# A new order of work at the start of cross attention, and probabilities moved by two queues, in a decoder layer

**Profile.** How to read it: one execution, slowest core, us unless ns; L and a number is a source line. 1 busy time by engine, 2 the same in 40 slices (tenths; PEclk the granted TensorE clock), 3 DMA queues, 4 the chain that set the end, 5 groups by cost and what they waited for, 6 DMA issues and landing times. The chain is left out here.

```text
span 1014.6 us, 20871 instructions
## 1 busy us (share of the span) xinstructions
PE 797.2 (79%) x6707; PEld 599.4 (59%) x6707; DVE 690.0 (68%) x1543; ACT 480.8 (47%) x927; POOL 413.3 (41%) x672
## 2 busy tenths in 40 slices
PE   4999999999999857999999999999732100019994
PEld 2677677766767544777777777777521000019883
DVE  4888788888887555777888888887536740007773
ACT  3755565556555314666665666666315300004441
POOL 5311231123110144565445555432212147746775
PEclk9999999999999878999999999999955555559997
DMA  4900000000000254100000001000002001123331
GB/s 132 204 23 11 10 10 21 10 10 10 10 1 1 53 89 78 42 13 22 22 21 21 21 22 40 10 0 2 1 11 89 1 27 54 53 69 84 104 103 39
DMA packets 49574, 39.17 MB, mean 39 GB/s; under 512 B 7778, under 2 KB 42980, under 8 KB 49264
## 3 DMA queue, kind: packets, MB, share of 16 engines
q1 hardware_dynamic: 44912, 29.83, 12.7%
q0 software_dynamic: 4320, 8.53, 2.5%
q10 hardware_dynamic: 288, 0.13, 0.1%
HBM read 20.69 MB, written 13.78 MB: 34 GB/s over the span
## 5 line engine op out<-in xcount | busy, mean ns | idle before, releaser
L903 DVE TENSOR_REDUCE self_mx<-self_sc 128x16 f32<-128x1024 f32 x64 | 78.4, 1225 | 30.4 <-PE self_sc L501 29.9
L377 POOL TENSOR_SCALAR kx<-self_kt,gmask,bkg 128x512 f32<-128x512 f32 x32 | 24.3, 768 | 172.2 <-ACT self_kt L746 172.2
L1213 PE MATMUL bank<-consts,e_xn 128*128 128x128 f32 x71 | 20.6, 289 | 93.7 <-DVE e_xn L1397 93.7
L794 ACT ACTIVATE cross_pts<-cross_pt 128x512 f32<-128x512 f32 x128 | 69.0, 589 | 49.2 <-PE cross_pt L516 49.1
L794 ACT ACTIVATE self_pts<-self_pt 128x512 f32<-128x512 f32 x128 | 68.9, 590 | 42.8 <-PE self_pt L516 42.4
L1397 DVE TENSOR_SCALAR e_xn<-row 128x128 f32<-128x128 f32 x71 | 26.0, 366 | 86.5 <-DMA row<-sorted_rows 86.0
L903 DVE TENSOR_REDUCE cross_mx<-cross_sc 128x16 f32<-128x1024 f32 x64 | 78.4, 1225 | 9.5 <-PE cross_sc L501 5.5
L1169 POOL DMA_INDIRECT out_dram<-orow,row x71 | 69.9, 985 | 32.7 <-DVE orow L1404 17.7
L910 DVE TENSOR_TENSOR self_sh<-self_sc,self_mx 128x1024 f32<-128x1024 f32 x64 | 78.4, 1225 | 6.9
L910 DVE TENSOR_TENSOR cross_sh<-cross_sc,cross_mx 128x1024 f32<-128x1024 f32 x64 | 78.2, 1222 | 4.7
L1164 POOL DMA_INDIRECT sorted_rows<-rows,slots x64 | 61.6, 962 | 46.4 <-DVE slots L1384 27.2
(11 more groups left out here) (269 smaller groups left out, 1964.3 us busy)
## 6 DMA issues: line engine op xcount, KB each, us to landing
sorted_rows<-pad SPq DMA_DIRECT2D x1, 4686.0 KB, 24.8
row<-sorted_rows SPq DMA_DIRECT2D x71, 66.0 KB, 1.9
self_xin<-x_tiles_dram SPq DMA_DIRECT2D x16, 256.0 KB, 2.8
cross_xin<-x_rows_dram SPq DMA_DIRECT2D x16, 256.0 KB, 2.8
ctxt<-ctx SPq DMA_DIRECT2D x62, 64.0 KB, 2.4
cross_ct<-ctx_turned_dram SPq DMA_DIRECT2D x11, 256.0 KB, 2.8
w<-w_dram SPq DMA_DIRECT2D x2, 1024.0 KB, 6.4
early<-ctx_turned_dram SPq DMA_DIRECT2D x5, 256.0 KB, 8.0
```

The lines of the kernel that those rows point to most:

```text
L377: nc.gpsimd.tensor_scalar(m.kx[:, fu, :, g, :], keys_of(f).rearrange("p (b k) -> p b k", b=UB), m.gmask[:, g:g + 1], m.bkg[:, n_att, g:g + ...
L794: nc.scalar.activation(pts[:, c % 2, jj, :, :], pt[:, jj, :, :], ACT.Exp).then_inc(exp_ready, 1)
L903: nc.vector.tensor_reduce(mx[:, c % 2, :], scores_of(c), AX.X, ALU.max).then_inc(max_ready, 1)
L1213: nc.tensor.transpose(px[n % 2], xn[:, n % 2, :], m.ident[:, :]).then_inc(xt_ready, 1)
```

**Starting point.**

| what | value |
|---|---|
| time, median of 3 (lowest to highest) | 1014.83 us (1014.55 to 1016.18) |
| the profiled execution: time, span | 1016.38 us, 1014.6 us |
| busy share of the span: PE, DVE, ACT, POOL | 79%, 68%, 47%, 41% |
| POOL, 4 tiles of one unit normalised (L368, at 370.22) | 1.74 us |
| DVE, 4 tiles of the first unit normalised (L969) | 3.24 us |
| POOL, context of one unit copied (L401) | 0.61 us |

**Task.**

```python
# x: (128, 64, 128)   ctx: (128, 64, 128)   16 heads of 8, 8 experts
x = x + self_attention(layernorm(x))                  # with a time bias
x = x + cross_attention(layernorm(x), ctx, ctx, mask)
x = x + ffn(layernorm(x))

def ffn(x):                                           # T = 8192 tokens, E = 8
    probs = softmax(x @ Wg)
    _, top_idx = top_k(probs.T, T // E)               # each expert's 1024 best tokens
    masked = where(selected, probs.T, -inf)
    tok2exp = where(assigned, argmax(masked, 0), argmax(probs.T, 0))
    return sum_e(where(tok2exp == e, weight, 0) * (gelu(x @ W1[e]) @ W2[e]))
```

**Patch.** In the prologue of the cross block the products and the normalisation of the first unit come ahead of the projections of the later contexts; the first unit's normalisation is shared between GpSimd (tiles 0 and 1) and VectorE (tiles 2 and 3); ScalarE expands all key groups of the first unit; the context and the input bias of the third unit are handled by GpSimd in the prologue, ahead of the second unit's normalisation. In the routing block four of the eight probability transfers are issued by ScalarE.

```diff
             def cross_unit(su, u):
-                if live(i, UNITS):
+                if live(i, UNITS) and not (known(i) and i == 2):
                     move_ctx(i)
                     wait_apart(pool, x_loaded[u], loads_done(su, 1))
                     nc.gpsimd.tensor_tensor(xin[:, u, :, :], xin[:, u, :, :], bo_tiles(0), ALU.add).then_inc(x_biased, 1)
+                if live(i, UNITS):
                     normalize_x(i, u)
...
                 move_ctx(0)
                 bias_x(0, 0)
-                spread_k(0, 0)
+                move_ctx(1)
                 pool.wait_ge(moments_ready, UT)
...
                 nc.gpsimd.tensor_tensor(rstd[:, :], veps[:, :], m.minus_half[:, :], ALU.pow).then_inc(rstd0_ready, 1)
-                move_ctx(1)
+                pool.wait_ge(rstd0_ready, 2)
+                for t in (0, 1):
+                    nc.gpsimd.tensor_scalar(xn[:, t, :], xin[:, 0, t, :], moments[:, t, 0:1], rstd[:, t:t + 1], ALU.subtract, ALU.mult)\
+                        .then_inc(xn_ready, 1)
                 bias_x(1, 1)
                 bias_x1(0, 0)
+                move_ctx(2)
+                wait_apart(pool, x_loaded[0], 32)
+                nc.gpsimd.tensor_tensor(xin[:, 0, :, :], xin[:, 0, :, :], bo_tiles(0), ALU.add).then_inc(x_biased, 1)
                 normalize_x(1, 1)
                 bias_x1(1, 1)
...
                 project_early(1)
-                project_early(2)
                 pe.wait_ge(v_ready, 2)
                 project_y(0, job)
+                project_early(2)
                 project_early(3)
-                project_early(4)
+                project_y(1, pv[:, :, :].rearrange("p g n -> p (g n)"))
                 pe.wait_ge(k_copied, 1)
                 pe.wait_ge(xn_ready, UT)
                 turn_tiles(turned_bank(0), xn, xt_ready)
-                project_y(1, pv[:, :, :].rearrange("p g n -> p (g n)"))
+                project_early_k(4)
                 pe.wait_ge(x1_ready, 1)
                 project_q(0)
+                project_early_v(4)
...
                 copy_k(0)
+                spread_k(0, 0, range(G))
                 copy_early(1)
                 copy_early(2)
-                spread_k(0, 0, range(G))
                 copy_early(3)
-                copy_early(4)
                 copy_x(0)
                 spread_q(0, 0, (0, 1))
+                copy_early(4)
...
-                for t in range(UT):
+                for t in (2, 3):
                     nc.vector.tensor_scalar(xn[:, t, :], xin[:, 0, t, :], moments[:, t, 0:1], rstd[:, t:t + 1], ALU.subtract, ALU.mult)\
                         .then_inc(xn_ready, 1)
...
                 keep_v(1)
-                keep_v(2)
                 add_y(0, job[:, :])
                 measure_first(0)
+                keep_v(2)
+                normalize_first()
                 keep_v(3)
-                normalize_first()
+                add_y(1, pv[:, :, :].rearrange("p g n -> p (g n)"))
+                measure_first(1)
+                spread_first_q()
                 keep_v(4)
-                add_y(1, pv[:, :, :].rearrange("p g n -> p (g n)"))
-                spread_first_q()
-                measure_first(1)
...
+        def move_probs(eng, experts):
+
+            for e in experts:
+                eng.dma_start(prx[16 * e:16 * e + 16, :], pr[:, e, :]).then_inc(probs_moved, 16)
...
             sp.wait_ge(probs_done, 1)
-            for e in range(E):
-                sp.dma_start(prx[16 * e:16 * e + 16, :], pr[:, e, :]).then_inc(probs_moved, 16)
+            move_probs(sp, range(0, E, 2))
...
             nc.scalar.activation(lg[:, :, :], lg[:, :, :], ACT.Exp).then_inc(exp_ready, 1)
+            act.wait_ge(probs_done, 1)
+            move_probs(act, range(1, E, 2))
```

More of the change, by code:

```diff
@@ L670, in unit, with early_bank, project_early_k, project_early_v @@
                         project_k(f, fu, n)
-            def project_early(f):
[L674 to L677, removed]
-                for t in range(UT):
-                    last = nc.tensor.matmul(banks[1][:, P * t:P * t + P], keys_in(f, 0)[:, P * t:P * t + P], wv, start=True, stop=True)
-                last.then_inc(v_done, 1)
+            def early_bank(f, jj):
+                return sc[(f - 1) % 2][:, jj, :, :, :].rearrange("p g b k -> p (g b k)")
+            def project_early_k(f):
+                wait(pe, k_copied, f - 1 if f > 2 else 0)
+                nc.tensor.matmul(early_bank(f, 0), wk, keys_in(f, 0), start=True, stop=True).then_inc(k_done, 1)
+            def project_early_v(f):
+                wait(pe, v_kept, f - 2)
+                for t in range(UT):
+                    last = nc.tensor.matmul(early_bank(f, 1)[:, P * t:P * t + P], keys_in(f, 0)[:, P * t:P * t + P], wv, start=True, stop=True)
+                last.then_inc(v_done, 1)
+            def project_early(f):
+                project_early_k(f)
+                project_early_v(f)
             def project_y(i, out):
@@ L716, in spread_k @@
                 for g in groups:
+                    if cross and known(f) and f == 0 and g in POOL_GROUPS:
+                        nc.scalar.activation(m.kx[:, fu, :, g, :], kt[:, :].rearrange("p (b k) -> p b k", b=UB), ACT.Identity,
+                                             bias=m.bkg[:, n_att, g:g + 1], scale=m.gmask[:, g:g + 1]).then_inc(k_ready_by_pool, 1)
                     if g not in POOL_GROUPS:
```

**Outcome.** About level: a run takes 0.32% less time than it did.

The changed kernel took 1011.82 us (median of 8 runs, 1010.45 to 1013.0), the kernel before 1014.63 us in its 8 runs beside it. The ratio is 0.9968 with a 95% interval of 0.9957 to 0.9979: between 2.1 and 4.4 us faster. The profiled execution of the changed kernel took 1013.0 us and spans 1011.2 us.

A forecast was written before the change was run, and what follows sets the result against it. The prediction took the fourth unit's input load, queued behind 48 context transfers on SyncE, as the cross entry's floor, and serial probability transfers as the search's limit. 1014.83 - 1.3 - 2.2 = 1011.3 us, range 1009.4 to 1013.3.

The forecast's parts named there:

- the mechanism: Search: eight probability transfers issue at 0.64 us each; four per queue start the last issue about 2.5 us earlier, counted 2.2.
- That the entry's gain would run into the fourth unit's load: Cross entry: first shift some 9 us earlier, but nearly all won ahead of 399.90 becomes longer waiting before the fourth unit's sum.
- some 7 us more on this case: Cross entry, against the forecast's reading: if the fourth load were not the floor, some 7 us more would go.
- That 1.3 us would pass through: Cross entry: SyncE starts the 48 context transfers earlier, at most 1.5 us, counted as 1.3 us.
- The product: Cross entry: the product moves from 353.67 to the second context's projection's place at 351.92, 1.75 us earlier.
- GpSimd's part: Cross entry: GpSimd has two tiles of normalisation, 0.87 us (half of 1.74), where it had a 0.61 us copy.
- The releaser: Cross entry: SyncE's 48 issues wait for the first unit's biased rows on GpSimd, at 359.83.
- The feared slowing of the two engines by each other: Cross entry: tiles on two engines slow each other, biased rows 0.3 us later; part of the 1016.6 us case; slower 0.04.
- The delay of ScalarE's Sign: Search: ScalarE's issues delay Sign, which has slack; in the 1016.6 us case it costs 1.5 us beyond the transfers' gain.

**Why the prediction came out as it did.**

The main cause of the measured 2.8 us (1014.63 to 1011.82 us) is the search's start: the probabilities are moved by four transfers on each of two queues instead of eight on one. With that alone the kernel took 1012.45 us, 2.0 us less (1.0 to 2.9), and in the profiles of the kernel before and the changed one the stretch from the routing block's first transfer to the first reading of the moved data went from 11.13 to 8.86 us. The forecast counted 2.2 us, and the mechanism held: the issue of a transfer costs SyncE 0.64 us, and the four last ones were what VectorE waited for. The rest is the cross entry, whose new order of work alone measured 0.8 us (1.8 faster to 0.2 slower).

*That the entry's gain would run into the fourth unit's load* was right, and it decided the size. The first shift, where VectorE first takes the maxima off the scores, came 9 us earlier and VectorE's wait ahead of the fourth unit's sum grew from 9.32 to 16.00 us. With that load issued after 16 instead of after all 48 context transfers the changed kernel took 996.47 us, 15.35 us less, and the kernel before 1006.19 us; so without this floor the change would have been worth 9.7 us, 7.0 of them at the fourth unit's sum. The forecast had put some 7 us more on this case, and 9.7 - 2.8 is 6.9.

The Trainium skill (Perfetto Trace Analysis, "What 'DMA-bound' means") says that a kernel can be bound by the sequencer that issues its transfers, which shows as a solid run of DMA slices on the issuing engine's track. The trace agrees for this stretch: SyncE's queue shows one merged run of 48 issues, 32.09 us long, right up to the load that GpSimd waits for.

*That 1.3 us would pass through*, by an earlier issue of the third unit's load and the 48 transfers behind it, is not confirmed: the time of the new entry alone fits it as well as half of it, and the traces speak for less. After the cross block's first transfer that load is issued 14.77, 14.87 and 15.36 us with the new entry and 15.89, 16.02 and 16.13 us with the old. But the first two are from executions in which TensorE's granted clock fell from 1.00 (2.4 GHz) to 0.50 (1.2 GHz) only within the us after that transfer, not in the us before it: over the 6 us from the transfer it was 0.72 there and 0.50 to 0.53 in the other four. TensorE had been busy for 2.8 of the 6 us before the transfer in all six. At the like clock, in one profile of the new entry against three of the old, the load comes 0.5 to 0.8 us earlier. The terms of the forecast, read there, are these.
- The product. It was to come 1.75 us earlier, and VectorE's sum behind it comes 1.5 to 1.7 us earlier (7.75 us after the first transfer instead of 9.20 to 9.43). This term was near.
- GpSimd's part. Two tiles of normalisation were put at 0.87 us in place of a copy of 0.61 us, 0.26 us more. They took 1.65 us. The 0.87 was half of a row of four tiles in which GpSimd adds the negative mean; the new tiles subtract the mean, and whether this form or VectorE's work beside them made them longer no run tells. This is the step that missed: from VectorE's sum to the load it takes 7.61 us instead of 6.70, 0.9 us more.
- The releaser. The forecast let SyncE wait for the first unit's biased rows on GpSimd. In the kernel before these ended at 361.09 (359.83 + 1.26); the load was issued at 361.46, right after VectorE's fourth normalised tile ended at 361.43 (358.19 + 3.24). The load waits for both, and the slower one was the normalisation. In the changed kernel it is the biased rows: they end at 361.75 (360.49 + 1.26) and the load is issued at 361.82. This gave 0.3 us that the forecast did not count, and it is contained in the 0.9.

*The feared slowing of the two engines by each other* is not what the rows show. VectorE's two tiles took 0.60 us, and its four in the kernel before had taken 3.24; GpSimd's second tile took 0.79 us though VectorE's two were over before it began. *The delay of ScalarE's Sign* was there (759.99 is 7.4 us after the routing block's first transfer, where it had been 4.5) and lay before the data came, at 761.43.

What the prediction did not have is the spread of executions. The clock at the block's start is one part of it. The 48 issues took 33.62 us in the profile that it read and 32.05 to 32.10 in three others, old entry and new; and from the fourth unit's sum to the routing block the four profiles with the fourth unit's load in its old place needed 353.2 to 354.6 us, in no order of old and new entry. Pieces of 1 us in one pair of profiles are therefore not put down to the change.

**What to carry to other kernels.**

When an order of work is tightened in a prologue, follow the first load that the loop needs back to its queue: a load behind a long run of issues has a date of its own, and everything won ahead of it turns into a longer wait. Here one line moved in the queue's order was worth 15 us and the whole change without it 2.8. A wait for two semaphores has to be read with both end times from the trace, since the one that looks natural may long be done when the other comes. And the price of an instruction is to be taken from a row of the same form in the same surroundings: a tile that was put at 0.44 us took 0.79 and 0.87 us where the change had placed it.

**What the runs showed of the hardware.**

VectorE's small normalisation tiles were held up beside GpSimd's instructions. The view is that of the tile's instructions, with the shortest, median and longest in ns. In the kernel before, VectorE worked beside GpSimd's copy (0.61 us) and its two biases (1.26 us each):

```profile
L969 DVE TENSOR_SCALAR cross_xn<-cross_xin,cross_moments,cross_rstd x4: 334/921/1302, 358.2 to 361.1; 128x128 f32<-128x128 f32 x4
```

```profile
358.04 0.61 POOL L401 COPY cross_yctx<-ctxt 128x512 f32<-128x512 f32 x1
...
358.61 1.26 POOL L443 TENSOR_TENSOR cross_xin<-cross_xin,bo_row 128x512 f32<-128x512 f32 x1
```

The second bias is at 359.83. VectorE's tiles took 0.54, 1.30, 1.30 and 0.33 us in turn; the last began at 361.1, when the second bias ended. In the changed kernel both engines normalise at once, and GpSimd normalises the later units alone:

```profile
L460 POOL TENSOR_SCALAR cross_xn<-cross_xin,cross_moments,cross_rstd x2: 787/828/868, 357.6 to 358.5; 128x128 f32<-128x128 f32 x2
L991 DVE TENSOR_SCALAR cross_xn<-cross_xin,cross_moments,cross_rstd x2: 341/344/346, 357.6 to 357.9; 128x128 f32<-128x128 f32 x2
L368 POOL TENSOR_SCALAR cross_xn<-cross_xin,cross_negmean,cross_rstd x60: 445/447/450, 367.3 to 667.2; 128x128 f32<-128x128 f32 x60
```

So a tile takes VectorE 0.33 to 0.35 us in the rows where it is short and up to 1.30 us, about the length of GpSimd's bias, beside that bias. The Trainium skill (SBUF — State Buffer, "SBUF: two separate sides") says that VectorE, in some of its operations, and GpSimd share one pair of ports, which whoever starts first holds for a whole instruction while the other stands still. The VectorE rows of the kernel before agree; what was not run is the same tile on VectorE with GpSimd at rest.

GpSimd's two tiles of L460 took 0.87 and 0.79 us, its 60 tiles of L368 0.45 us each. That VectorE's tiles caused this is not shown: the second tile of L460 began at 358.5, when VectorE's two were over (357.64 + 0.60 = 358.24). L460 subtracts the mean where L368 adds its negative; no run puts the form and the neighbour apart.
